# The context fold of a gated cross-attention and expert kernel: loads reordered, chunks converted by halves, jobs of two banks, V and u alternating with m

## Chip, core and metric

The kernel runs on one core of one Trainium2 chip. The metric is the device time of one launch in microseconds (us). TensorE (PE) multiplies, ScalarE (ACT) and VectorE (DVE) empty its PSUM banks, GpSimd (POOL) does side work, and SyncE's queue (SP) starts the DMAs.

## What is computed

```python
def reference(x, ctx, ...):          # x (4, 2048, 512), ctx (4, 77, 512), 16 heads of 64
    q = layernorm(layernorm(x)) @ w_q;  k, v = split(ctx @ w_kv)
    attn = softmax(q_h @ k_h.T / 8)                      # per batch and head, 77 keys
    x = x + tanh(g_xattn) * tanh(gate) * (concat(attn @ v_h) @ w_out + b_out)
    y = layernorm(x)                                     # then a gate picks 2 of 10 experts, 8 real
    return x + tanh(g_ffn) * sum_e w_e * (y @ expert_w[e] + expert_b[e])
```

Since the context is short, the kernel folds the weights with it before it touches `x`: per batch and head `m = w_q,h @ k_h.T / 8` (512 x 77) and `u = v_h @ w_out,h` (77 x 512). Attention over the tokens then needs only `z @ m`, a softmax and `p @ u`. Every float32 operand of a product is split in two float16 parts, `hi` and `lo`, and a product is three matmuls (hi hi, hi lo, lo hi).

## The kernel before

`fold_context` makes `m` and `u`; `attend` runs over 64 tiles of 128 tokens, `run_experts` over the expert lists. The change is in `fold_context` and in the small block ahead of it (L1970 to L1979), which loads the identity and ends with a barrier of all engines.

The fold is a sequence of jobs. A job is a group of matmuls into one PSUM bank (128 x 512 float32); then ACT writes the hi part to SBUF (L442), and DVE writes lo, which is the bank less the hi part, after ACT's hi is there (L493). Eight banks go round: job n may start when job n-8 has been emptied by both (`bank`, waits on `hi_ready` and `lo_ready`). ACT and DVE take the jobs in the order of PE. In order they are:

- 4 jobs that transpose the context (PE L342), 1 for the gate weights (L349);
- 8 jobs for K (L362), each 12 matmuls of 128 x 308, then 8 for V (L362), written to `v_block` by heads, so that each bank takes two evictions of 64 x 308;
- 8 jobs that transpose `w_q` (L371);
- 64 jobs for `m`: matmuls with 64 rows (L383), two heads side by side in the array, so 32 pairs of jobs, 6 matmuls each;
- 40 jobs for `u` (L401, with the bias L405), 53 matmuls of 512 columns per batch.

`w_kv` comes in four chunks of 1 MB, two for K and two for V. Each is split whole into hi (ACT L423) and lo (DVE L469) before PE may use it. ACT also makes the hi part of the two halves of `w_out` (L429) and POOL the lo part (L505, L507). Some layer-norm work for the first tiles (`measure`, L482, L487, L438) stands between the u jobs.

SP issues the loads in order: context, four small vectors, gate weights, `w_kv`, `w_q`, then the rest; last come the stores of `u` to DRAM (L325). `attend` begins after all engines have left the fold's block.

Of the kernel before, what the change touches and what calls it, by code (L numbers as in the profile page):

```python
# [70 lines left out]
W_STEP = COLS  # L71

# [14 lines left out]
class Rows:  # L87


    def __init__(self, stack, nc):  # L90
# [9 lines left out]
        self.u_stored = [sem(f"u_stored{i}") for i in range(8)]  # L100
# [26 lines left out]
def fold_context(nc, ident, wq, wkv, wout, b_out, gate, g_xattn, ctx, arena, m_all, u_dram, u_sb, table,  # L127
                 x_in, ln_gamma, ln_beta, gate_w, g_ffn, row):
    NB = 8
    US = 8  # L130
# [3 lines left out]
    MEASURED, NORMALIZED, SPLIT, TURNED, THIRD = 4, 10, 18, 26, 30  # L134
    C_SCALE, W16, K_SCALE = 16.0, 64.0, 16.0
# [4 lines left out]

    G0 = DT
    K0 = G0 + 1
    V0 = K0 + PAIRS
    WQ0 = V0 + PAIRS
    M0 = WQ0 + PAIRS
    NM = DT * HEADS
    U0 = M0 + NM
    NU = BATCH * KT
    CK = BATCH * KEYS
    HALVES = (slice(0, DH), slice(DH, P))  # L150
    with ExitStack() as stack:  # L151
# [7 lines left out]
        CHUNK = 2 * DT * D  # L159
        k_parts = arena[:, 0:2 * PAIRS * CK].rearrange("p (l m c) -> p l m c", l=2, m=PAIRS)  # L160
        at = [2 * PAIRS * CK] + [REGION + n * CHUNK for n in range(KV_CHUNKS - 1 + WQ_CHUNKS)]
        raws = [arena[:, a:a + CHUNK].bitcast(F32).rearrange("p (t n) -> p t n", t=DT) for a in at]
        raw_kv, raw_wq = raws[:KV_CHUNKS], raws[KV_CHUNKS:]
        at = REGION + (KV_CHUNKS - 1 + WQ_CHUNKS) * CHUNK
        kvw_parts = arena[:, at:at + KV_CHUNKS * CHUNK].rearrange("p (c l t n) -> p c l t n", c=KV_CHUNKS, l=2, t=DT)
        at += KV_CHUNKS * CHUNK
        ctxT = arena[:, at:at + 2 * DT * CK].rearrange("p (l t c) -> p l t c", l=2, t=DT)

        lent = u_sb[:].rearrange("p k l n -> p (k l n)")
        ctx_sb = lent[0:KEYS, 0:2 * BATCH * D].bitcast(F32).rearrange("p (b d) -> p b d", b=BATCH)  # L170
        gate_rows = lent[0:GATES, 2 * BATCH * D:2 * (BATCH + 1) * D].bitcast(F32)
        raw_wout = lent[:, 0:2 * PAIRS * D].bitcast(F32).rearrange("p (m n) -> p m n", m=PAIRS)

        v_block = sb("v_block", [P, 2, BATCH, COLS], F16)
        wout_parts = sb("wout_parts", [P, PAIRS, 2, D], F16)
        wq_parts = sb("wq_parts", [P, 2, PAIRS, D], F16)
        u_stage = wq_parts[:].rearrange("p l m n -> p (l m n)").rearrange("p (u l n) -> p u l n", u=US, l=2)
        fill = sb("fill", [P, FILL, 4])
        bias = sb("bias", [1, D])
        bias_parts = sb("bias_parts", [1, 2, D], F16)  # L180
        ones_row = sb("ones_row", [1, KEYS], F16)
# [15 lines left out]
        chunk_hi_ready = sem("chunk_hi_ready")  # L197
        chunk_lo_ready = sem("chunk_lo_ready")
# [10 lines left out]
        def by_head(to, part, m, a):  # L209

            h = 2 * m + a
            return to[HALVES[a], part, :, h * KEYS:(h + 1) * KEYS]

        def u_job(n):
            b, k = divmod(n, KT)
            return b, k, P if k < KT - 1 else LAST

        def staged(n):

            b, k, _ = u_job(n)  # L220
            if b == 0:
                return 0 if k == KT - 1 else None
            return n - KT + 1

        def job(n):


            bank = banks[n % NB]
            if n == G0:
                return [(row.gate_parts[:, :, 0, :], row.gate_parts[:, :, 1, :], row.gate_parts[:, :, 0, :],  # L230
                         bank[:, 0:DT * GATES].rearrange("p (t g) -> p t g", t=DT), G_SCALE)]
            if n < K0:
                return [(ctxT[:, 0, n], ctxT[:, 1, n], ctxT[:, 0, n], bank[:, 0:CK], C_SCALE)]
            if n < V0:
                m = n - K0
                return [(k_parts[:, 0, m], k_parts[:, 1, m], k_parts[:, 0, m], bank[:, 0:CK], K_SCALE / (C_SCALE * W16))]
            if n < WQ0:
                m = n - V0
                return [(by_head(v_block, 0, m, a), by_head(v_block, 1, m, a), by_head(v_block, 0, m, a),
                         bank[HALVES[a], 0:CK].rearrange("p (b j) -> p b j", b=BATCH), K_SCALE / (C_SCALE * W16))  # L240
                        for a in range(2)]
            if n < M0:
                m = n - WQ0
                return [(wq_parts[:, 0, m], wq_parts[:, 1, m], wq_parts[:, 0, m], bank[:], W16)]
            if n < U0:
                t, h = divmod(n - M0, HEADS)
                cols = slice(h * KEYS, (h + 1) * KEYS)
                hi = m_all[:, :, t, 0, cols]
                return [(hi, m_all[:, :, t, 1, cols], hi, bank[:, 0:CK].rearrange("p (b j) -> p b j", b=BATCH),
                         M_SCALE * DH ** -0.5 / (K_SCALE * W16))]  # L250
            _, k, rows = u_job(n - U0)
            q = staged(n - U0)
            to = u_sb[:, k] if q is None else u_stage[0:rows, q % US]
            return [(to[:, 0], to[:, 1], to[:, 0], bank[0:rows, :], u_gain[0:rows, :])]

        def u_pieces(n):

            b, k, rows = u_job(n)
            stage = u_stage[:, staged(n) % US]
            if b > 0:  # L260
                return [(stage[0:rows], u_dram[b, k * P:k * P + rows])]
            return [(stage[0:LAST, 0:1].broadcast_to([LAST, 2, D]), u_sb[0:LAST, k]),
                    (stage[0:ROOM, 1], u_sb[LAST:P, k, 0]),
                    (stage[ROOM:LAST, 1], u_sb[LAST:LAST_LO, k, 1])]
# [4 lines left out]

        def stage_free(engine, n):  # L270

            q = staged(n - U0) if n >= U0 else None
            if q is not None and q >= US:
                engine.wait_ge(u_stored[q % US], u_stores(q % US, q - US))
# [5 lines left out]
        def _(sp):  # L280
            def load_columns(to, src, c, signal):
                sp.dma_start(to, src[:, c * D:(c + 1) * D].rearrange("(t p) n -> p t n", p=P)).then_inc(signal, 16)

            sp.dma_start(ctx_sb[:], ctx.rearrange("b j d -> j b d")).then_inc(ctx_in, 16)
            sp.dma_start(gates[:, 0:1], gate.rearrange("(a b) -> a b", a=1).broadcast_to([P, 1])).then_inc(small_in, 16)
# [3 lines left out]
            sp.dma_start(gate_rows[:], gate_w).then_inc(gate_rows_in, 16)  # L289
            for c in range(KV_CHUNKS):  # L290
                load_columns(raw_kv[c], wkv, c, kv_in[c])
            for c in range(WQ_CHUNKS):
                load_columns(raw_wq[c], wq, c, wq_in[c])
            sp.wait_ge(product_ready, K0)
            for c in range(WOUT_CHUNKS):
# [5 lines left out]
                         fill[:].rearrange("p r w -> p (r w)").unsqueeze(1).broadcast_to([P, FILLS, FILL * 4]),  # L301
# [8 lines left out]
            for n in range(NU):  # L310
                if staged(n) is not None:
                    sp.wait_ge(hi_ready, U0 + n + 1)
                    sp.wait_ge(lo_ready, U0 + n + 1)
# [16 lines left out]
        def _(pe):  # L330
# [6 lines left out]

            pe.wait_ge(ctx_in, 16)
            for t in range(DT):
                out = bank(t)  # L340
                for b in range(BATCH):
                    last = pe.transpose(out[:, b * KEYS:(b + 1) * KEYS], ctx_sb[:, b, t * P:(t + 1) * P],  # L342
                                        ident[0:KEYS, 0:KEYS])
                last.then_inc(product_ready, 1)

            out = bank(G0)
            pe.wait_ge(gate_rows_in, 16)
            for t in range(DT):
                last = pe.transpose(out[:, t * GATES:(t + 1) * GATES], gate_rows[:, t * P:(t + 1) * P],  # L349
                                    ident[0:GATES, 0:GATES])  # L350
            last.then_inc(product_ready, 1)

            pe.wait_ge(hi_ready, DT)
            pe.wait_ge(lo_ready, DT)
            for m in range(2 * PAIRS):
                out = bank(K0 + m)
                c, col = divmod(m * P, D)
                pe.wait_ge(chunk_hi_ready, c + 1)
                pe.wait_ge(chunk_lo_ready, c + 1)
                for t in range(DT):  # L360
                    for wp, cp in PRODUCTS:
                        last = pe.matmul(out[:, 0:CK], kvw_parts[:, c, wp, t, col:col + P], ctxT[:, cp, t, :],  # L362
                                         start=(t == 0 and (wp, cp) == PRODUCTS[0]),
                                         stop=(t == DT - 1 and (wp, cp) == PRODUCTS[-1]))
                last.then_inc(product_ready, 1)
# [8 lines left out]
            for n in range(0, NM, 2):  # L374
                t, h = divmod(n, HEADS)
                m = h // 2
                if t == 0:
                    pe.wait_ge(hi_ready, WQ0 + m + 1)
                    pe.wait_ge(lo_ready, WQ0 + m + 1)
# [1646 lines left out]
```

## Time and profile before

| | us |
|---|---|
| median of 3 runs | 1410.46 (1410.23 to 1413.06) |
| the profiled execution, device time | 1406.35 |
| its span, first to last instruction | 1404.6 |
| the fold in it, to the first instruction of `attend` | 130.3 |

All engines of the fold run side by side, so a share of busy time says little; what counts is which engine the others wait for in each stage. Behind the fold PE is the busiest engine (93% of the span over all). The numbers of the next sections are times from the start of the span.

### The profile page before, as it was taken

Reading aid. Unit: us, or ns where it says so; the run is one execution under the profiler, and the core shown is the slowest. Engines: PE = TensorE matmul, PEld = TensorE weight load, DVE = VectorE, ACT = ScalarE, POOL = GpSimd, SP = SyncE. Lnnn points to the kernel's source line nnn. Section 1 sums busy time; section 2 is a strip of 40 time slices with the busy share of each in tenths; the row PEclk is TensorE's granted clock in tenths of the full one; section 3 lists DMA queues with packets and bytes.
Section 4 is the critical chain, followed back from the end, with each engine's and each line's share of the span. In section 5 each row is a group of like instructions: output and inputs, shape, how many; then the busy total and the mean of one; then the engine's idle time right before and its main releaser. Section 6 shows DMA issues by size and latency. Waiting matters only on the chain. (4 is left out here: it accounts for less than half of the span.)

```text
span 1404.6 us, 30397 instructions
## 1 busy us (share of the span) xinstructions
PE 1310.8 (93%) x7339; PEld 672.7 (48%) x7340; DVE 1107.7 (79%) x2855; ACT 760.3 (54%) x2781; POOL 695.2 (49%) x645
## 2 busy tenths in 40 slices
PE   5899999999999999999999999993998888999997
PEld 4433555555555555555555555541444444455443
DVE  3885888999999999999999999976566655666665
ACT  3865666656665666666656666652443333434332
POOL 1321233355446445545445545545666655666664
PEclk9999999999999999999999999996999999999999
DMA  8125788878977879987779877873455435677772
GB/s 286 66 94 172 164 194 195 183 183 215 235 183 178 192 186 224 215 189 184 187 176 245 209 181 178 185 173 114 120 146 139 142 132 179 215 243 233 231 228 94
DMA packets 413346, 255.90 MB, mean 182 GB/s; under 512 B 339155, under 2 KB 350483, under 8 KB 413125
## 3 DMA queue, kind: packets, MB, share of 16 engines
q1 hardware_dynamic: 385413, 180.63, 52.7%
q0 software_dynamic: 27840, 74.18, 16.7%
q8 instruction: 40, 0.66, 0.2%
q14 instruction: 53, 0.43, 0.1%
HBM read 111.61 MB, written 75.01 MB: 133 GB/s over the span
## 5 line engine op out<-in xcount | busy, mean ns | idle before, releaser
L839 PE MATMUL scores<-arena,zT 128*128 (+2 forms) x2304 | 414.8, 338 | 2.5 <-PEq L151 2.5
L954 ACT ACTIVATE expd<-scores,less 128x77 f32<-128x77 f32 x1024 | 317.9, 329 | 181.0 <-DVE less L1058 180.0
L854 PE MATMUL mix<-u_sb,pT 128*128 128x512 f16 x1728 | 383.5, 379 | 1.1 <-issue 0.6
L1806 PE MATMUL out_bank<-arena,expert_yT 128*128 x1440 | 336.5, 384 | 3.8 <-DVE token_out L1912 2.4
L839 PEld LDWEIGHTS scores<-arena,zT 128*128 128x128 f16 x2304 | 220.6, 98 | 169.4 <-issue 5.1
L854 PEld LDWEIGHTS mix<-u_sb,pT 128*128 128x128 f16 x1728 | 169.0, 98 | 198.2 <-issue 0.7
L1806 PEld LDWEIGHTS out_bank<-arena,expert_yT 128*128 128x128 f16 x1440 | 142.7, 99 | 152.6 <-issue 13.3
L954 ACT ACTIVATION_READ_ACCUMULATOR expd<-scores,less 128x1 f32 x1024 | 213.8, 209 | 0.0
L1831 ACT CAST expert_yT<-yT_bank 128x512 f16<-128x512 f32 x120 | 70.3, 586 | 221.3 <-PE yT_bank L1793 95.3
L1528 POOL DMA_INDIRECT table<-payload,row_i x128 | 159.1, 1243 | 59.8 <-issue 35.6
L1425 POOL TENSOR_TENSOR z_parts<-z,z_parts 128x512 f16<-128x512 f32 x62 | 71.8, 1157 | 192.6 <-ACT z_parts L945 192.6
L1919 DVE SCALAR_TENSOR_TENSOR result<-out_bank,slots,biased 128x512 f32<-128x512 f32 x120 | 90.1, 751 | 97.2 <-PE out_bank L1806 51.8
L1430 POOL TENSOR_TENSOR x_moments<-x_spread,minus_half 128x1 f32<-128x1 f32 x64 | 65.4, 1023 | 132.0 <-DVE x_spread L1093 125.8
L1884 DVE TENSOR_TENSOR expert_yT<-yT_bank,expert_yT 128x512 f16<-128x512 f32 x120 | 82.5, 688 | 55.9 <-issue 40.5
L1056 DVE TENSOR_REDUCE top<-scores 128x5 f32<-128x385 f32 (+1 forms) x192 | 111.1, 579 | 3.7 <-PE scores L839 3.6
L1793 PE MATMUL yT_bank<-ident,expert_y 128*128 128x128 f32 x480 | 75.7, 281 | 37.7 <-ACT expert_y L1839 27.5
L1730 POOL DMA_INDIRECT two_ring<-comb,token x66 | 73.3, 1111 | 57.1 <-DVE token_out L1912 23.3
L1066 DVE SCALAR_TENSOR_TENSOR expd<-expd,inverse 128x1232 f32<-128x1232 f32 x64 | 92.3, 1442 | 2.2
L1793 PEld LDWEIGHTS yT_bank<-ident,expert_y 128*128 128x128 f32 x480 | 56.2, 142 | 74.7 <-ACT expert_y L1839 47.4
L1074 DVE TENSOR_TENSOR p_parts<-expd,p_parts 128x1232 f16<-128x1232 f32 x64 | 91.8, 1434 | 0.0
L1751 POOL DMA_INDIRECT out_dram<-result,token_out x70 | 75.0, 1072 | 26.4 <-issue 17.2
L1730 POOL DMA_INDIRECT one_ring<-comb,token x50 | 58.2, 1164 | 46.4 <-DVE token_out L1909 28.6
(181 smaller groups left out, 1673.5 us busy)
## 6 DMA issues: line engine op xcount, KB each, us to landing
comb<-x_out SPq DMA_DIRECT2D x64, 512.0 KB, 3.2
x_ln<-in_x_dram SPq DMA_DIRECT2D x64, 256.0 KB
x_res<-in_x_dram SPq DMA_DIRECT2D x64, 256.0 KB
w_raw<-in_L_ffn_expert_w_dram SPq DMA_DIRECT2D x64, 128.0 KB, 2.3
u_dram<-wq_parts SPq DMA_DIRECT2D x27, 256.0 KB, 2.0
u_sb<-u_dram SPq DMA_DIRECT2D x6, 1024.0 KB, 7.5
arena<-in_L_xattn_w_kv_dram SPq DMA_DIRECT2D x4, 1024.0 KB, 11.9
slots<-table SPq DMA_DIRECT2D x150, 2.0 KB
```

The costliest lines, as they stand in the source:

```text
L839: last = pe.matmul(scores[s][k][:, 0:n], zT[:, s, zp, t, :], m, start=(t == 0 and (zp, mp) == PRODUCTS[0]), stop=(t == DT - 1 and (zp, mp) ...
L854: last = pe.matmul(mix[:], pT[:, s, pp, k, :], u_sb[:, k, up, :], start=(k == 0 and (pp, up) == PRODUCTS[0]), stop=False)
L954: last = act.activation(expd[:, s, h * KEYS:(h + 1) * KEYS], scores[s][k][:, at:at + KEYS], ACT.Exp, bias=less[:, s, h:h + 1], scale=1.0 / ...
L1056: dve.tensor_reduce(top[:, s, h0:h0 + nh], bank, AX_X, ALU.max).then_inc(top_ready, 1)
L1066: dve.scalar_tensor_tensor(e, e, P_SCALE, inverse[:, s].unsqueeze(2).broadcast_to([P, HEADS, KEYS]), ALU.mult, ALU.mult).then_inc(p_ready, 1)
L1074: dve.tensor_tensor(p_parts[:, 1, 0:COLS], expd[:, s, :], p_parts[:, 0, 0:COLS], ALU.subtract).then_inc(p_lo_ready, 1)
L1528: pool.indirect_dma_start(table, bass.IndirectOffsetOnAxis(ap=self.row_i[:, side, TOP_K * t + k:TOP_K * t + k + 1], axis=0), self.payload[ ...
L1730: pool.indirect_dma_start(to, None, source, bass.IndirectOffsetOnAxis(ap=rows, axis=0), bounds_check=source.shape[0] - 1, oob_is_err=False ...
L1793: last = pe.transpose(c.yT_bank[s][:, t, :], y[:, s, t * P:(t + 1) * P], ident[:])
L1806: last = pe.matmul(c.out_bank[s][:], yT[:, s, yp, t, :], w_of[:, bass.ds(e, 1), t, wp * D:(wp + 1) * D].rearrange("p a n -> p (a n)"), sta ...
L1884: dve.tensor_tensor(yT[:, s, 1], c.yT_bank[s][:], yT[:, s, 0], ALU.subtract).then_inc(c.y_lo_ready, 1)
L1919: dve.scalar_tensor_tensor(result[:, s, :], c.out_bank[buffer(s)][:], own, biased[:, buffer(s), :], ALU.mult, ALU.add).then_inc(c.result_r ...
```

## The change

- The identity's load and its conversion move into the fold's block, and the block ahead of it, with its barrier, is gone.
- SP issues identity, context, the two K chunks, both `w_q` chunks and the gate weights; then each V chunk when the raw buffer of a K chunk has been converted (`kvw_lo_ready`), then the four small vectors, `w_out` and the rest.
- A chunk of `w_kv` is converted in halves of 128 x 1024, and a projection waits for one half at a time.
- A job fills two banks: there are four slots of two banks (`NB` = 4). Job n waits for job n-4. One eviction takes 128 x 616 or 128 x 1024; a V job still takes four of 64 x 308 on each engine.
- The order is a list, `SEQ`: context, K, gates, `w_q`; then V job, four m jobs, four times; then u jobs, with one m job behind four of every five. An m job is one pair of heads, so there are 32; 16 stand with V and 16 with u.
- For m the scale has moved into `w_q`'s eviction, and DVE's lo is a plain subtraction (L562).
- ACT's steps between the jobs stand in `AFTER`: the conversions of V's chunks behind K's third job and `w_q`'s second, `w_out` behind `w_q`'s last and V's second, the tanh of the gates behind V's first.
- The u staging buffer has four slots of two tiles in memory of its own.

```diff
-    NB = 8
+    NB = 4
...
+    SEQ = [("ctx", n) for n in range(DT // 2)] + [("k", n) for n in range(TWOS)] + [("gates", 0)]
+    SEQ += [("wq", n) for n in range(TWOS)]
+    for n in range(TWOS):
+        SEQ += [("v", n)] + [("m", 4 * n + k) for k in range(4)]
+    for n in range(NU):
+        SEQ += [("u", n)]
+        if n % KD < 4:
+            SEQ += [("m", 4 * TWOS + n - n // KD)]
...
-        banks = [stack.enter_context(nc.psum_tensor(f"fold{i}", [P, 512], F32)) for i in range(NB)]
+        banks = [stack.enter_context(nc.psum_tensor(f"fold{i}", [P, 2, 512], F32)) for i in range(NB)]
...
+            for c in range(2, KV_CHUNKS):
+                sp.wait_ge(kvw_lo_ready, 2 * (c - 1))
+                load_columns(raw_kv[c], wkv, c, kv_in[c])
...
+            def project(m, out):
+                c, col = divmod(m * P, D)
+                for h in range(2):
+                    pe.wait_ge(kvw_hi_ready, 2 * c + h + 1)
+                    pe.wait_ge(kvw_lo_ready, 2 * c + h + 1)
...
+        AFTER = {("ctx", DT // 2 - 1): [("kvw", 0), ("kvw", 1), ("kvw", 2), ("kvw", 3)], ("k", 2): [("kvw", 4), ("kvw", 5)],
+                 ("wq", 1): [("kvw", 6), ("kvw", 7)], ("wq", 3): [("wout", 0)], ("v", 0): [("gains", 0)],
+                 ("v", 1): [("wout", 1)]}
...
+                    if what == "m":
+                        last = dve.tensor_tensor(lo, sums, hi, ALU.subtract)
...
-        with nc.Block() as block:
-            @block.sync
-            def _(sp):
-                sp.dma_start(ident[:], identity).then_inc(ident_in, 16)
```

Three places show the moved order. First SP's queue at the start, before:

```order
L1973 DMA ident<-in_identity_dram 128x128
L1970 UNCONDITIONAL_BRANCH
L279 UNCONDITIONAL_BRANCH
L284 DMA u_sb<-in_ctx_dram 77x4x512
L285 DMA gates<-in_L_xattn_gate_dram 128x1
L286 DMA gates<-in_g_xattn_dram 128x1
L287 DMA gates<-in_g_ffn_dram 128x1
L288 DMA bias<-in_L_xattn_b_out_dram 1x512
L289 DMA u_sb<-in_L_ffn_gate_w_dram 10x512
L282 DMA arena<-in_L_xattn_w_kv_dram 128x4x512 x4
L282 DMA arena<-in_L_xattn_w_q_dram 128x4x512 x2
```

The same place after:

```order
L299 DMA ident<-in_identity_dram 128x128
L300 DMA u_sb<-in_ctx_dram 77x4x512
L297 DMA arena<-in_L_xattn_w_kv_dram 128x4x512 x2
L297 DMA arena<-in_L_xattn_w_q_dram 128x4x512 x2
L305 DMA u_sb<-in_L_ffn_gate_w_dram 10x512
L297 DMA arena<-in_L_xattn_w_kv_dram 128x4x512 x2
```

The context and K's two chunks (the first two of `in_L_xattn_w_kv`) now stand directly behind the identity, without the block's end between them, and V's chunks behind `w_q`.

Next ACT from K's last jobs to m, before (`arena` holds the parts of K and m, L423 converts a chunk, L429 `w_out`):

```order
L442 ACTIVATE arena<-fold 128x308 x4
L423 ACTIVATE arena<-arena 128x2048
L442 ACTIVATE v_block<-fold 64x4x77 x16
L442 ACTIVATE wq_parts<-fold 128x512 x8
L442 ACTIVATE arena<-fold 128x4x77 x8
L429 ACTIVATE wout_parts<-u_sb 128x4x512
```

After (L473 converts half a chunk, L478 `w_out`, L482 and L483 the gates and the bias):

```order
L502 ACTIVATE wq_parts<-fold 128x1024 x2
L473 ACTIVATE arena<-arena 128x1024 x2
L502 ACTIVATE wq_parts<-fold 128x1024 x2
L478 ACTIVATE wout_parts<-u_sb 128x4x512
L502 ACTIVATE v_block<-fold 64x4x77 x4
L482 ACTIVATE tanhs<-gates 128x3
L483 ACTIVATE bias_parts<-u_sb 1x512
L502 ACTIVATE arena<-fold 128x2x4x77 x4
L502 ACTIVATE v_block<-fold 64x4x77 x4
L478 ACTIVATE wout_parts<-u_sb 128x4x512
L502 ACTIVATE arena<-fold 128x2x4x77 x4
```

V's sixteen evictions in a row have become four groups of four between m's, and two halves of a chunk, two of `w_q`'s evictions and half of `w_out` stand ahead of the first.

Last PE from V to the first u tiles, before:

```order
L362 MATMUL fold<-arena 128x308 x192
L371 MATMUL fold<-ident,arena 128x128 x32
L383 MATMUL fold<-arena,wq_parts 128x308 x192
L401 MATMUL fold<-wout_parts,v_block 128x512
L405 MATMUL fold<-bias_parts,ones_row 77x512 x2
L401 MATMUL fold<-wout_parts,v_block 128x512 x5
```

After (L375 projects K and V, L392 transposes `w_q`, L401 is m, L422 u):

```order
L375 MATMUL fold<-arena 128x308 x96
L383 MATMUL fold<-ident,u_sb 128x10 x4
L392 MATMUL fold<-ident,arena 128x128 x32
L375 MATMUL fold<-arena 128x308 x24
L401 MATMUL fold<-arena,wq_parts 128x308 x24
L375 MATMUL fold<-arena 128x308 x24
L401 MATMUL fold<-arena,wq_parts 128x308 x24
```

The 192 projections in one piece are now 96 for K, then four pieces of 24 for V with 24 matmuls of m, four pairs of heads, between them.

## Rows read from the trace of the kernel before

**Rows 1.** Stretches of the fold: length, busy us (instructions) per engine, PEclk, DMA share, GB/s.

```profile
core 0: us, PE busy (x) PEld busy (x) DVE busy (x) ACT busy (x) POOL busy (x), PEclk, DMA share, GB/s
18.90:32.90 14.00, 13.97 (x97) 9.93 (x98) 7.66 (x9) 4.96 (x9) 0.00 (x0) 1.00 1.05 386
32.90:45.45 12.55, 12.55 (x98) 9.32 (x96) 8.88 (x15) 8.06 (x16) 0.00 (x0) 1.00 0.74 244
45.45:49.00 3.55, 3.55 (x34) 3.43 (x32) 2.89 (x7) 3.30 (x8) 0.00 (x0) 1.00 0.01 2
49.00:76.65 27.65, 19.05 (x194) 8.45 (x192) 25.81 (x64) 26.43 (x68) 18.86 (x4) 0.94 0.00 1
76.65:127.80 51.15, 51.15 (x214) 17.62 (x212) 35.38 (x58) 28.36 (x44) 3.94 (x5) 1.00 0.44 156
```

**Rows 2.** Timeline of PE: start, length, engine, line, operation, count, [idle before it, who ended it].

```profile
8.77 2.31 PE L342 MATMUL fold<-ident,u_sb 77*128 77x77 f32 x16 [8.77 <-DMA u_sb<-in_ctx_dram]
...
18.93 26.70 PE L362 MATMUL fold<-arena 128*128 128x308 f16 x192 [6.33 <-DVE arena L469]
...
52.58 3.74 PE L383 MATMUL fold<-arena,wq_parts 64*128 64x308 f16 x30 [0.63 <-DVE wq_parts L493]
...
76.18 0.57 PE L383 MATMUL fold<-arena,wq_parts 64*128 64x308 f16 x6 [0.20 <-DVE arena L493]
76.68 0.39 PE L401 MATMUL fold<-wout_parts,v_block 128*128 128x512 f16 x1
```

**Rows 3.** Timeline of ACT, columns as in Rows 2.

```profile
12.35 1.32 ACT L442 ACTIVATE arena<-fold 128x308 f16<-128x308 f32 x4
...
14.55 1.91 ACT L423 ACTIVATE arena<-arena 128x2048 f16<-128x2048 f32 x1 [0.79 <-DMA arena<-in_L_xattn_w_kv_dram]
17.28 1.91 ACT L423 ACTIVATE arena<-arena 128x2048 f16<-128x2048 f32 x1 [0.81 <-DMA arena<-in_L_xattn_w_kv_dram]
...
44.09 0.86 ACT L442 ACTIVATE v_block<-fold 64x308 f16<-64x308 f32 x2 [0.71 <-PE fold L362]
45.66 0.87 ACT L442 ACTIVATE v_block<-fold 64x308 f16<-64x308 f32 x2 [0.71 <-PE fold L362]
46.56 4.03 ACT L442 ACTIVATE wq_parts<-fold 128x512 f16<-128x512 f32 x8
...
83.81 1.33 ACT L442 ACTIVATE u_sb<-fold,u_gain 128x512 f16<-128x512 f32 x2 [0.61 <-PE fold L401]
```

**Rows 4.** Timeline of DVE, columns as in Rows 2.

```profile
12.48 0.68 DVE L463 SCALAR_TENSOR_TENSOR bias_parts<-bias,bias_parts 1x512 f16<-1x512 f32 x1 [0.29 <-ACT bias_parts L419]
...
16.49 2.29 DVE L469 SCALAR_TENSOR_TENSOR arena<-arena 128x2048 f16<-128x2048 f32 x1 [1.69 <-ACT arena L423]
...
46.56 0.97 DVE L493 SCALAR_TENSOR_TENSOR v_block<-fold,v_block 64x308 f16<-64x308 f32 x2 [0.60 <-ACT v_block L442]
47.56 4.87 DVE L493 SCALAR_TENSOR_TENSOR wq_parts<-fold,wq_parts 128x512 f16<-128x512 f32 x8
...
62.07 17.05 DVE L493 SCALAR_TENSOR_TENSOR arena<-fold,arena 128x308 f16<-128x308 f32 x44 [0.92 <-ACT arena L442]
...
127.84 1.51 DVE L493 SCALAR_TENSOR_TENSOR wq_parts<-fold,u_gain,wq_parts 128x512 f16<-128x512 f32 x2 [0.76 <-ACT wq_parts L442]
```

**Rows 5.** Timeline of SP's DMA issues, columns as in Rows 2.

```profile
0.81 0.39 SPq L1973 DMA_DIRECT2D ident<-in_identity_dram  x1
3.53 0.37 SPq L284 DMA_DIRECT2D u_sb<-in_ctx_dram  x1
...
130.30 0.36 SPq L785 DMA_DIRECT2D gate_bias<-in_L_ffn_gate_b_dram  x1
```

**Rows 6.** Short stretches of PE: length, busy us (matmuls), PEclk, DMA share, GB/s.

```profile
19.00:21.50 2.50, 2.50 (x11) 1.00 1.05 388
23.00:25.50 2.50, 2.50 (x21) 1.00 1.05 388
49.05:52.40 3.35, 1.71 (x19) 1.00 0.01 2
52.50:55.80 3.30, 3.22 (x26) 0.50 0.00 0
```

**Rows 7.** Line L362 (K and V): count, shortest, median and longest in ns, first and last start.

```profile
L362 PE MATMUL fold<-arena x192: 292/294/463, 18.9 to 45.3; 128*128 128x308 f16 x192
```

More of the change, by code:

```diff
@@ L207, in fold_context @@
         table_clear = sem("table_clear")
[L209 to L216, printed above, removed]
         def staged(n):
-            b, k, _ = u_job(n)
+            b, j = divmod(n, KD)
             if b == 0:
[L222 to L254, printed above, removed]
@@ new lines, in staged, with head_of, job @@
+                return 0 if j == KD - 1 else None
+            return n - KD + 1
+        def head_of(to, h):
+            return to[:, :, h * KEYS:(h + 1) * KEYS]
+        def job(what, n):
+            bank = banks[AT[what, n] % NB]
+            keys = bank[:, :, 0:CK]
+            two = slice(2 * n, 2 * n + 2)
+            if what == "ctx":
+                return [(ctxT[:, 0, two], ctxT[:, 1, two], keys, C_SCALE)]
+            if what == "k":
+                return [(k_parts[:, 0, two], k_parts[:, 1, two], keys, K_SCALE / (C_SCALE * W16))]
+            if what == "gates":
+                return [(row.gate_parts[:, :, 0, :], row.gate_parts[:, :, 1, :],
+                         bank[:, 0, 0:DT * GATES].rearrange("p (t g) -> p t g", t=DT), G_SCALE)]
+            if what == "wq":
+                return [(wq_parts[:, 0, two], wq_parts[:, 1, two], bank[:], WQ_SCALE)]
+            if what == "v":
+                return [(head_of(v_block[half, 0], 4 * n + 2 * k + a), head_of(v_block[half, 1], 4 * n + 2 * k + a),
+                         bank[half, k, 0:CK].rearrange("p (b j) -> p b j", b=BATCH), V_SCALE / (C_SCALE * W16))
+                        for k in range(2) for a, half in enumerate(HALVES)]
+            if what == "m":
+                t, m = divmod(n, PAIRS)
+                hi, lo = (m_all[:, :, t, part, m * PAIR_KEYS:(m + 1) * PAIR_KEYS].rearrange("p b (a j) -> p a b j", a=2)
+                          for part in range(2))
+                return [(hi, lo, keys.rearrange("p a (b j) -> p a b j", b=BATCH), 1.0)]
+            q = staged(n)
+            to = u_sb[:, two] if q is None else u_stage[:, q % US]
+            return [(to[:, :, 0], to[:, :, 1], bank[:], u_gain[:])]
@@ new lines, in _ @@
+                if what == "gains":
+                    act.wait_ge(small_in, 64)
+                    act.activation(tanhs[:], gates[:], ACT.Tanh).then_inc(tanh_ready, 1)
+                    act.mul(bias_parts[:, 0], bias[:], W16).then_inc(bias_hi_ready, 1)
+                    continue
+                if what == "v" and n == 0:
+                    act.wait_ge(v_clear, 1)
+                if what == "m" and n == 0:
+                    act.wait_ge(kvw_lo_ready, 2 * KV_CHUNKS)
+                if what == "u":
+                    if n == 0:
+                        act.wait_ge(gain_ready, 1)
+                    if n == SPLIT:
+                        for i in range(2):
+                            act.wait_ge(row.affine_done, i + 1)
+                            act.copy(row.z_parts[:, i, 0, :], row.z[:, i, :]).then_inc(row.z_hi_ready, 1)
+                    q = staged(n)
+                    if q is not None and q >= US:
+                        act.wait_ge(u_stored[q % US], u_stores(q % US, q - US))
@@ L442, in _ @@
+                act.wait_ge(product_ready, AT[what, n] + 1)
+                for hi, lo, sums, scale in job(what, n):
                     last = act.activation(hi, sums, ACT.Copy, scale=scale)
```

366 lines of the change are left out of this document (191 added, 175 removed).

## Prediction

> **What bounds the fold now.** I read the stretches first [rows 1], then the timelines of the four engines [rows 2 to 5], then PE's pace in short stretches [rows 6]. PE idles until 18.93, waiting first for the context's load and at last for DVE's lo part of W_kv's first chunk [rows 2]. From then on it works without a gap through K (14.0 us), V (12.55 us), w_q (3.55 us) and u (51.15 us): in all four, busy time equals length [rows 1]. The exception is m: 27.65 us long, PE busy for 19.05 by modelled ends, while DVE and ACT are busy for 25.8 and 26.4 [rows 1]. There DVE sets the pace, 44 evictions of 308 columns in 17.05 us, 0.39 each [rows 4]. So an edit can gain in two places: before 18.93, and the slack of PE in m. The evictions of V have slack too, since ACT takes 0.86 for a V job and waits 0.71 for the next [rows 3].
>
> The profiled execution took 1406.35 us, about 4 us below the median of the runs shown (1410.46). I add up the difference within that execution and put it onto the median.
>
> **Prices.** ACT empties 308 columns in 0.33 (1.32 for 4) and 512 in 0.50 (4.03 for 8), so 0.85 ns per column: 616 columns 0.59, 1024 columns 0.94; for u, which takes 0.67 per 512, 1.1 [rows 3]. DVE: 0.39 and 0.61, so 1.08 ns per column, 616 columns 0.72 and 1024 columns 1.16, for u (0.75 per 512) 1.3 [rows 4]. Two-bank evictions aren't in this trace; they lie between one and two of the single ones, and I take the slope. A V job of two banks keeps its four pieces of 64 x 308: ACT 4 x 0.43 = 1.73, DVE 4 x 0.485 = 1.94 [rows 3, 4]. A projection of 12 matmuls takes 1.57 (ACT's starts at 44.09 and 45.66 [rows 3]), so a V job 3.14. Signals: the last V matmul ends at 45.63 [rows 2] and ACT starts at 45.66 [rows 3]; as a matmul's end lies 0.16 behind the moment when the next could start (0.29 long [rows 7], 1.57 / 12 = 0.13 apart), 0.2 goes from PE to ACT, 0.03 from ACT to DVE. DVE's last w_q eviction ends at 52.43 [rows 4] and PE starts m at 52.58 [rows 2]: 0.15 from DVE to PE. An m job costs PE 0.50, the distance from the last one's start to u's first [rows 2].
>
> **The start.** SP issued the context at 3.53, behind the identity's block; now right behind the identity, at 0.81 + 0.39 = 1.20 [rows 5]. It was there 5.24 after its issue [rows 2, 5], so now at 6.45. The transposes take 2.31: 8.75. W_kv's first chunk stands next in the queue, and one such chunk came 2.73 behind the other [rows 3]: 9.2. ACT is through with the context's last eviction at about 9.5 and converts half a chunk in 1.91 / 2 = 0.96, DVE in 2.29 / 2 = 1.15 [rows 3, 4], and a signal: K begins at 11.8 instead of 18.93, **7.1 us earlier**. Bounds: 11.0, if the context lands sooner for want of the small vectors, and 13.3, if the identity and context hold the chunk back by 1.5. The chunks for V, issued later, land some 2.73 apart after w_q's two and the gates, by about 23; K and w_q cover that, as they cover the gates' tanh, now needed by the first u. K itself stays at 14.0, its first dozen matmuls still at half pace (11 in 2.5 us against 21 [rows 6]): it ends at 25.8. The gates (about 0.6) and w_q (3.55) follow: PE is ready for V at 30.0.
>
> **V with half of m.** This is the step that decides. With four slots, the V job of a turn holds its slot until ACT and then DVE have been through all four pieces, for `hi_ready` is raised by the last piece only. The fourth m job of the turn needs the slot of that V job, and the next V job needs the slot of the turn's first m job, whose eviction is queued behind V's on both engines. So a turn is a ring: V on PE 3.14, signal 0.2, ACT 1.73, DVE 0.03 + 1.94, DVE's first m 0.03 + 0.75, signal 0.15: **8.0 us**, while PE has only 3.14 + 4 x 0.50 = 5.1 of work. The first turn is longer, since ACT has four evictions of w_q (3.8), two half chunks (1.9) and half of w_out (1.91, as a chunk [rows 3]) from about 27.5 on: V's pieces start at 35.1, DVE has them at 38.8, then the bias's 0.68 [rows 4], m's 0.75 and the signal: the second V begins at 40.4, a turn of 10.4. In the second, the other half of w_out delays m's hi by 0.5: 8.5. With 8.0 twice the stage is 34.9 us and u begins at 64.9. Before, V and all of m took 12.55 + 27.65 = 40.2 [rows 1]; now 34.9 and, inside u, 16 x 0.50 = 8.0: **2.7 us more**. The interleaving gives nothing back at full clock, for DVE no longer works through a row of evictions: V's chain, ACT then DVE, is bare in each turn.
>
> **u and the end.** u's own matmuls stay, 51.15 [rows 1]; per pair of tiles PE has 2.5 of u and 0.5 of m, DVE 1.3 and 0.7, so PE is the bound, and the m jobs only add their 8.0. PE ends at 64.9 + 51.15 + 8.0 = 124.1, before at 127.8. Then follow 0.2, ACT's 1.1, DVE's 1.3, the 0.95 that lay between DVE's end at 129.35 [rows 4] and `attend`'s first issue at 130.30 [rows 5], and a second store's issue, 0.4 [rows 5]: 128.0 instead of 130.3. Nothing behind the fold is touched. **At full clock the sum is -2.3 us** (-7.1 start, +0.6 gates, +2.7 V and m, 0 for u, +1.5 end).
>
> **The clock.** The stretch 49.05 to 52.40, in which PE ran three m jobs and waited between them, was followed by 3.3 us at a granted 0.50, that is 1.2 GHz, with 26 matmul records where PE never stopped [rows 6]; after that the grant was 1.00 again. It cost little there, since DVE was the bound. In the new stage PE waits in each turn for about 3 us of 8, bunched behind the third m job with one short m job in it, and for longer in the first turn (from 33.5 to 40 with less than 2 us of work). That is as idle as the stretch that brought 0.50, and what then runs at half pace is the next V job, which lies on the ring. Each such stretch costs up to half of 3.3 us, 1.65. None is the lower bound, five (the w_q jobs' end and u's first too) the upper, 0 to 8.3; I take four, one per turn, **+6.6 us**, because each wait is like the row.
>
> The Trainium skill bears on this in "TensorE: Matmul & The Clock Gate", section "A second HAM failure mode: psum-queue depth-cycling": a kernel that cycled through PSUM banks paused between groups of matmuls often enough for the clock to fall and come back again and again. By that rule the time is my forecast, without it the first rival. The trace agrees once, at 52.5, with 0.50.
>
> Sum: -2.3 + 6.6 = +4.3. That is 1410.7 for the profiled execution and **1414.8** on the median.
>
> **Rivals.**
> 1. The clock stays up. For it: behind 57 PE waited in m too, and the mean grant of the stage is 0.94, one fall in 27.65 us [rows 1]. Against it: those waits are 0.20 long [rows 2], the new ones several us. Time: 1410.46 - 2.3 = 1408.2.
> 2. PE sets the pace of the V stage, as the change's order would have it: the evictions of V and m hide behind matmuls, four turns of 5.1. It decides if the pieces of V leave ACT and DVE side by side, or the slots suffice. Then the stage is 20.6 instead of 34.9, 14.3 less, no wait is long enough for the clock: -16.6, 1393.9. Against it: one slot per V job and the counting of `hi_ready`.
> 3. V's pieces go through faster, at the full-height rates of 0.33 and 0.39 [rows 3, 4] instead of 0.43 and 0.485, since two banks alternate: 0.8 less per turn, 3.2 in all: 1411.6, or 1405.0 if the clock stays up.
> 4. The loads don't come sooner: W_kv's chunk lands 2.7 later, since three transfers share the queue at the start; K begins at 14.5: 1417.5.
>
> **How the numbers follow.** Chances: forecast 0.47, rival 1 0.26, rival 2 0.07, rival 3 0.13 (0.08 with the falls), rival 4 0.07. A measurement of this kernel can tell about 0.2%, 2.8 us, from no change. Slower by more: most of the forecast (0.40) and rival 4: 0.47. Same: the rest of the forecast (three falls, +2.7), rival 3 with falls, most of rival 1: 0.32. Faster: rival 2, rival 3 without falls, the lower part of rival 1: 0.21. The range runs from rival 1 and 3 at full clock with an early start, 1404.0, to five falls and a late K, 1418.5; it leaves out rival 2 and the tails, some 0.14.
>
> **What would show it.** PE's first K matmul near 11.8; V's four jobs 8 us apart or more, with PE waiting for DVE's `v_block` ahead of each turn's last m job; granted 0.50 in three or four stretches between 35 and 75; u's first matmul at 65 (full clock) to 72; PE's last u matmul near 124 + 6. If the V jobs are 5 us apart, or the grant stays 1.00 throughout, the forecast is wrong.

## The result, and the profile after

The changed kernel takes 1418.39 us (median of 10 runs, 1414.36 to 1421.64), the kernel before on the same chip 1409.81 (10 runs, 1404.55 to 1414.99). The ratio is **1.0062, 95% interval 1.0044 to 1.0081**: 8.6 us slower, at least 6.2 and at most 11.4. The forecast was slower by 4.3; the sign held, the size came out double. The profiled execution has a span of 1410.3 us (before 1404.6), and its page begins:

```profile
span 1410.3 us, 30170 instructions
## 1 busy us (share of the span) xinstructions
PE 1315.5 (93%) x7339; PEld 673.3 (48%) x7340; DVE 1105.9 (78%) x2797; ACT 753.3 (53%) x2724; POOL 695.3 (49%) x645
```

The timeline of PE of the changed kernel, which answers to [rows 2] (columns as there):

```profile
11.79 14.45 PE L375 MATMUL fold<-arena 128*128 128x308 f16 x96 [3.07 <-DVE arena L525]
...
30.07 3.31 PE L375 MATMUL fold<-arena 128*128 128x308 f16 x24
...
40.46 6.01 PE L375 MATMUL fold<-arena 128*128 128x308 f16 x24 [1.07 <-ACT arena L502]
...
50.34 0.57 PE L401 MATMUL fold<-arena,wq_parts 64*128 64x308 f16 x6 [2.58 <-issue]
51.84 3.31 PE L375 MATMUL fold<-arena 128*128 128x308 f16 x24 [0.93 <-ACT arena L502]
...
59.04 0.57 PE L401 MATMUL fold<-arena,wq_parts 64*128 64x308 f16 x6 [2.61 <-DVE v_block L564]
59.83 4.89 PE L375 MATMUL fold<-arena 128*128 128x308 f16 x24 [0.22 <-issue]
...
69.41 0.38 PE L422 MATMUL fold<-wout_parts,v_block 128*128 128x512 f16 x1 [0.22 <-DVE arena L562]
...
134.84 20.61 PE L910 MATMUL scores<-arena,zT 128*128 128x462 f16 x108 [3.97 <-PEq L161]
155.28 2.97 PE L925 MATMUL mix<-u_sb,pT 128*128 128x512 f16 x13
```

K begins at 11.79 instead of 18.93. The four V jobs (L375 with x24) begin 10.39, 11.38 and 7.99 us apart, and u begins 9.58 after the last. In each turn PE waits some 2.6 us ahead of the last m job (L401). The second and the fourth V job take 6.01 and 4.89 instead of 3.31. u begins at 69.41 instead of 76.68, and yet `attend` (L910) begins at 134.84, where it began at 130.34. The ring itself stands in the timelines of ACT and DVE, whose rows answer to [rows 3] and [rows 4]. First ACT:

```profile
33.18 1.93 ACT L478 ACTIVATE wout_parts<-u_sb 128x2048 f16<-128x2048 f32 x1
34.98 1.73 ACT L502 ACTIVATE v_block<-fold 64x308 f16<-64x308 f32 x4
...
55.18 1.73 ACT L502 ACTIVATE v_block<-fold 64x308 f16<-64x308 f32 x4 [2.54 <-PE fold L375]
```

and DVE:

```profile
36.74 1.95 DVE L564 SCALAR_TENSOR_TENSOR v_block<-fold,v_block 64x308 f16<-64x308 f32 x4 [1.15 <-ACT v_block L502]
...
56.95 1.95 DVE L564 SCALAR_TENSOR_TENSOR v_block<-fold,v_block 64x308 f16<-64x308 f32 x4 [3.10 <-ACT v_block L502]
```

V's last projection of the third turn ends, ACT works for 1.73, then DVE for 1.95, one behind the other, and only then does PE get a slot. The clock of these stretches, with PE's busy time, answers to [rows 6] (columns as in [rows 1]):

```profile
core 0: us, PE busy (x) PEld busy (x) DVE busy (x) ACT busy (x) POOL busy (x), PEclk, DMA share, GB/s
40.50:46.40 5.90, 5.90 (x24) 3.31 (x24) 1.98 (x3) 0.00 (x0) 4.15 (x2) 0.53 0.02 7
46.50:51.80 5.30, 1.83 (x24) 0.95 (x23) 2.77 (x6) 5.20 (x8) 1.52 (x1) 1.00 0.00 0
51.90:55.10 3.20, 3.20 (x26) 2.19 (x27) 1.95 (x3) 0.74 (x2) 3.20 (x1) 1.00 0.00 0
59.90:64.60 4.70, 4.70 (x24) 2.82 (x23) 1.94 (x3) 0.44 (x1) 0.00 (x0) 0.66 0.00 0
69.50:73.40 3.90, 3.90 (x10) 0.99 (x10) 1.93 (x3) 0.42 (x1) 0.00 (x0) 0.56 0.02 4
134.90:138.20 3.30, 3.30 (x9) 1.25 (x10) 1.67 (x5) 0.00 (x0) 2.42 (x9) 0.50 0.69 156
```

The grant is about half in the second V job, in the fourth, and at the start of u, and it is 0.50 in a place of which the prediction did not speak: the first 3.3 us of `attend`, behind a wait of 3.97. In stretches of the trace: at 39.2 for 6.8 us, at 59.7, 69.9 and 134.8 for 3.4 each.

### The profile page after: what moved, and what is told of

Read it like the earlier page. It is cut to its first block and busy times, and to the rows that moved or that the text cites. A ratio compares the mean times of both kernels' runs of the same rounds, so it can differ in the third digit from the quotient of the medians.

```text
span 1410.3 us, 30170 instructions
## 1 busy us (share of the span) xinstructions
PE 1315.5 (93%) x7339; PEld 673.3 (48%) x7340; DVE 1105.9 (78%) x2797; ACT 753.3 (53%) x2724; POOL 695.3 (49%) x645
## 5 line engine op out<-in xcount | busy, mean ns | idle before, releaser
L910 PE MATMUL scores<-arena,zT 128*128 (+2 forms) x2304 | 414.8, 338 | 4.0 <-PEq L161 4.0
L910 PEld LDWEIGHTS scores<-arena,zT 128*128 128x128 f16 x2304 | 220.6, 98 | 170.8 <-issue 6.5
L1864 PE MATMUL yT_bank<-ident,expert_y 128*128 128x128 f32 x480 | 75.9, 281 | 37.6 <-ACT expert_y L1910 25.8
## 6 DMA issues: line engine op xcount, KB each, us to landing
w_raw<-in_L_ffn_expert_w_dram SPq DMA_DIRECT2D x64, 128.0 KB, 2.3
```

Of the source, the lines that this page charges most:

```text
L910: last = pe.matmul(scores[s][k][:, 0:n], zT[:, s, zp, t, :], m, start=(t == 0 and (zp, mp) == PRODUCTS[0]), stop=(t == DT - 1 and (zp, mp) ...
L1864: last = pe.transpose(c.yT_bank[s][:, t, :], y[:, s, t * P:(t + 1) * P], ident[:])
```

## The experiments

Each ratio is that of a kernel to the kernel before on the same chip; chips differ (medians of the kernel before: 1398.24, 1407.96, 1408.24, 1409.81), so times of different chips are not compared. Places within the fold are compared across chips.

**The changed kernel again**, unedited, so that its profile is not one execution.

> The changed kernel as it is, once more. The first profile showed 4.5 us more up to the first issue of the next stage and 1.2 us more behind it, the ten timed runs 8.6 us more. Theory A: the fold costs more in most executions than in the one profiled, since the clock's falls come at other places in each; then this profile's fold ends later than 134.8, and the rest stays near 1275. Theory B: what lies behind the fold became slower by 3 to 4 us; then the fold ends near 134.8 here and the rest is above 1277. Theory C: noise of the kernel before; then the ratio of this run's rounds comes out near 1.004.

1408.37 to 1398.24: 1.0063 [1.0035, 1.0091]. The loss repeats. PE in the changed kernel's second execution, the first V job and the end:

```profile
30.82 3.31 PE L375 MATMUL fold<-arena 128*128 128x308 f16 x24
...
137.13 21.42 PE L910 MATMUL scores<-arena,zT 128*128 128x462 f16 x108 [3.97 <-PEq L161]
158.38 2.97 PE L925 MATMUL mix<-u_sb,pT 128*128 128x512 f16 x13
```

This time the low grants came at 39.7 and 70.4 (6.8 us each) and 53.4 (3.4), so where they fall varies, and again at the start of `attend` (135.3, 6.8 us). That is the expectation's theory A for the fold, which ends 2.3 us later here.

**The kernel before, twice more.** Two further executions of the unedited kernel before, whose profile had been a single one.

> The kernel before, unchanged, for its profile on this chip. Theory A (the profile of the kernel before that I started from was a slow fold): its fold ends earlier here, at 128 to 129.5 instead of 130.3, so that the true difference of the folds is 6 us or more. Theory B (something behind the fold is faster in the kernel before): the fold ends at 130.3, and the part from the next stage's first matmul to the end of its last is 819.3 or less, against 819.5 to 822 in the five profiles with the new fold.

> The kernel before, unchanged, a second profile on the same chip, to see how far its stages scatter. Theory A: the fold ends at 128 to 130.3, by where the clock falls in m. Theory B: 130.3 again.

PE in the first and then in the second of them, as in [rows 2]:

```profile
130.91 18.97 PE L839 MATMUL scores<-arena,zT 128*128 128x462 f16 x108 [2.54 <-PEq L151]
149.72 4.48 PE L854 MATMUL mix<-u_sb,pT 128*128 128x512 f16 x20
```

```profile
130.82 18.97 PE L839 MATMUL scores<-arena,zT 128*128 128x462 f16 x108 [2.54 <-PEq L151]
149.63 4.70 PE L854 MATMUL mix<-u_sb,pT 128*128 128x512 f16 x21
```

The folds end at 130.9 and 130.8, so both theories of an earlier end fail. From the first score to the first product with u (the first tile below) they need 18.8 us, at full clock. The profile that the prediction was made from shows 20.5 there (130.34 to 150.83), with its clock at 0.50 for 3.4 us from 131.0. So behind a wait of 2.54 the clock fell in one execution of three, and the given profile was that one. Behind 3.97 it fell in every execution of the changed kernel.

**All of V first.** The turns are undone, the rest of the change stays.

```diff
-    for n in range(TWOS):
-        SEQ += [("v", n)] + [("m", 4 * n + k) for k in range(4)]
+    SEQ += [("v", n) for n in range(TWOS)] + [("m", n) for n in range(4 * TWOS)]
```

> The changed kernel with one thing undone: the four V jobs stand in a row again, then the first sixteen m jobs, then u with the other sixteen. My theory (V's eviction, ACT then DVE, lies bare in a ring of slots in each turn, and the clock falls in the waits): V follows itself at PE's pace, some 3.2 us apart as soon as ACT has caught up, the sixteen m jobs go at DVE's 0.73 each, u's first matmul at about 56 us instead of 69.4, the first issue of the next stage at 121 to 123 instead of 134.8, so 12 to 13 us below the changed kernel and about 8 below the kernel before. Rival (four slots of two banks are too few in any order): V and m take some 39 us as now, u begins at 66 or later, no gain over the changed kernel beyond 3 us.

1393.37 to 1398.24: 0.9950 [0.9925, 0.9976], so 0.5% faster than the kernel before, and 15.0 us faster than the changed kernel on the same chip (1408.37). PE:

```profile
31.19 12.75 PE L374 MATMUL fold<-arena 128*128 128x308 f16 x96
...
48.09 9.21 PE L400 MATMUL fold<-arena,wq_parts 64*128 64x308 f16 x78 [1.41 <-ACT arena L501]
57.39 0.38 PE L421 MATMUL fold<-wout_parts,v_block 128*128 128x512 f16 x1
```

V runs through in 12.75, and u begins at 57.39, 12.75 earlier than the 70.14 of the changed kernel's second execution; `attend` begins 15.9 earlier (121.23 for 137.13), since u's stage has no low grant here. The interleaving of V with m costs more than the whole loss; loads, halves and jobs of two banks are a gain without it. Two low grants are left up to the first tile: at 47.4, in m, for 3.4 us, and at the start of `attend`, from 119.2 for 6.8; that tile took 21.2.

**Two m jobs per V job.** Three jobs to a turn, which four slots can hold; the other m jobs go between those of u.

```diff
-        SEQ += [("v", n)] + [("m", 4 * n + k) for k in range(4)]
+        SEQ += [("v", n), ("m", 2 * n), ("m", 2 * n + 1)]
+    rest = [("m", n) for n in range(2 * TWOS, 8 * TWOS)]
...
-        SEQ += [("u", n)]
-        if n % KD < 4:
-            SEQ += [("m", 4 * TWOS + n - n // KD)]
+        SEQ += [("u", n)] + [rest.pop(0) for _ in range(2 if n % KD == 1 else 1)]
```

> The changed kernel with two m jobs behind each V job instead of four; the other 24 stand with u. My theory: with three jobs a turn and four slots, the next V job no longer needs a slot whose eviction is queued behind the last V, the ring is open, and turns 2 to 4 are 4.2 to 4.8 us apart instead of 8.7 to 9.6; u begins at about 52.5, the next stage at 119 to 121, some 14 us below the changed kernel and 10 below the kernel before. Rival (taking turns between V and m as such costs the time, by switching between matmul shapes and eviction shapes): turns stay near 8 us less two m jobs, 7 us, u begins at 60 and gains little, since u grows by 4 us.

1396.05 to 1398.24: 0.9977 [0.9954, 1.0000]. PE:

```profile
29.62 3.31 PE L374 MATMUL fold<-arena 128*128 128x308 f16 x24
...
35.25 3.31 PE L374 MATMUL fold<-arena 128*128 128x308 f16 x24 [0.56 <-issue]
...
40.72 3.31 PE L374 MATMUL fold<-arena 128*128 128x308 f16 x24
...
44.85 3.32 PE L374 MATMUL fold<-arena 128*128 128x308 f16 x24
...
52.25 0.59 PE L421 MATMUL fold<-wout_parts,v_block 128*128 128x512 f16 x1 [2.97 <-DVE v_block L563]
```

The turns shrink to 5.6, 5.5 and 4.1. V's evictions are the same as before; so it was not their price that set 8.0, but that the next V job had to wait for them. u begins 17.9 earlier than in the changed kernel (70.14). Of this, only some 12 us reach the end, since u now has more m jobs in it, and since the wait of 2.97 ahead of u was followed by 6.8 us at half clock. Expected were 14 below the changed kernel and 10 below the kernel before; the second came to some 3, with no change at the edge of the interval.

**The clock kept up in the turns.** Repeated products fill PE's waits in each turn: an m job is summed up again, from its first product, and gives the same result.

```diff
+                times = {0: 2 if n == 0 else 1, 1: 2 if n == 1 else 1, 2: 7, 3: 3 if n < 12 else 1}[n % 4] if n < 16 else 1
-                for wp, kp in PRODUCTS:
+                for wp, kp in PRODUCTS * times:
```

> The changed kernel with the third m job of each V turn multiplied seven times over instead of once and some neighbours two or three times, with the same result: PE then works through most of the waits of the V stage, the slots and evictions stay as they are. My theory of the clock: the granted clock stays at 1.00 through the V stage, the second and fourth V job take 3.3 us again instead of 6.0 and 4.9, u begins near 64 instead of 69.4, and the next stage at about 129 instead of 134.8. Rival (the clock is no cause; the ring alone is): u begins at 69 as now or later, since PE has 12 us more work.

1400.71 to 1398.24: 1.0012 [0.9988, 1.0036]. PE's V jobs and first u, and below them the V stage and the u stage as windows:

```profile
30.24 3.31 PE L375 MATMUL fold<-arena 128*128 128x308 f16 x24
...
40.63 3.31 PE L375 MATMUL fold<-arena 128*128 128x308 f16 x24 [0.32 <-issue]
...
49.29 3.31 PE L375 MATMUL fold<-arena 128*128 128x308 f16 x24
...
56.49 1.35 PE L402 MATMUL fold<-arena,wq_parts 64*128 64x308 f16 x18 [0.26 <-DVE v_block L565]
57.78 3.32 PE L375 MATMUL fold<-arena 128*128 128x308 f16 x24
...
65.80 0.38 PE L423 MATMUL fold<-wout_parts,v_block 128*128 128x512 f16 x1 [0.22 <-DVE arena L563]
```

```profile
30.10:65.80 35.70, 33.64 (x388) 23.25 (x386) 23.87 (x38) 24.25 (x40) 18.89 (x4) 1.00 0.27 90
65.90:125.50 59.60, 59.60 (x308) 20.05 (x307) 42.25 (x51) 31.86 (x38) 3.94 (x5) 1.00 0.38 133
```

The grant is 1.00 from V to u's last product, and the ring is still there: 10.39, 8.66, 8.49 and 8.02. That is the ring at full clock, but for 0.5 in the third turn: there the repeated products make the last m job (L402) 1.35 long, where it takes 0.57 in the changed kernel, whose own third turn, without a fall, is 7.99. `attend` begins at 129.63, against 134.84 and 137.13 with the falls. Its first tile still took 21.4 us, its clock being at 0.50 from 128.0 for 6.8 us, behind the unchanged wait of 3.97.

**Work in the last wait.** PE gets 14 products whose results nobody reads, into the free bank behind the last u.

```diff
+            rest = bank(len(SEQ))
+            for _ in range(14):
+                pe.matmul(rest[:, 0, :], wq_parts[:, 0, 0, 0:P], wout_parts[:, 0, 0, :], start=True, stop=True)
```

> The changed kernel with 14 matmuls of 512 columns behind PE's last u matmul, into a free slot that nobody reads; nothing else. In the two profiles of the changed kernel PE waits 4.0 us there, 2.5 us in the one of the kernel before, and the clock stood at 0.50 for 3.4 and 6.8 us around the first tiles of the next stage. Theory: this wait costs a part of what the timed runs show beyond the fold; the granted clock is 1.00 as the next stage begins, and the stretch from its first matmul to its last is 1 to 2 us shorter than the 819.5 and 820.6 seen. Rival: the clock there matters to nobody, since the first tile waits for softmax anyway; that stretch stays at 819.5 or more.

PE at the start of `attend`:

```profile
136.60 18.97 PE L913 MATMUL scores<-arena,zT 128*128 128x462 f16 x108 [0.95 <-PEq L161]
155.41 4.91 PE L928 MATMUL mix<-u_sb,pT 128*128 128x512 f16 x22
```

The wait shrinks to 0.95 and the first tile to 18.8 us. One run, 1412.45, beside a median of 1407.96; it tells the place and not the total, as the fold had low grants for 17 us in it (u from 71.17).

**Both at once**: the repeated products in the turns and the 14 at the end, with the changed kernel's order, slots and evictions.

> The changed kernel with both fillers: the m jobs multiplied several times over in the waits of the V stage, and 14 matmuls that nobody reads behind the last u matmul. Slots, evictions, loads and order are those of the change. My theory (the clock is what made the change slow, in the V stage, in u's first jobs and in the next stage's first tile): granted 1.00 from K to the end of attention, u begins at 65.8, the next stage at 129.6, its sixth tile 73.5 us later, as in the kernel before at its best; 1 to 2 us below the kernel before, and about 9 below the changed kernel, ratio 0.998 to 1.000. Rival (something else behind the fold costs 2 to 3 us): ratio 1.002 or more although the clock stays up.

1409.72 to 1408.24: **1.0008 [0.9990, 1.0026]**. PE:

```profile
131.40 18.97 PE L914 MATMUL scores<-arena,zT 128*128 128x462 f16 x108 [0.95 <-PEq L161]
150.21 5.13 PE L929 MATMUL mix<-u_sb,pT 128*128 128x512 f16 x23
```

With the clock at 1.00 from V to the end of `attend`, the loss is gone, and so is any gain. The ratio falls between what the theory and the rival expected, and `attend` begins 1.8 later than expected, as K took 15.62 in this execution and V began at 32.00. This separates the two halves of the account: what the clock cost (1.0062 or 1.0063 against 1.0008, some 0.55%, 7.7 us), and the rest of the change, which adds up to nothing that can be measured. Most of the 0.55% comes with the repeated products alone (1.0012); what the 14 at the end add, 1.0012 to 1.0008, lies within the intervals, so the price of the last wait is read from traces only. And the filled kernels are not the changed one in all else: the last tile of `attend` (its products with u begin at 945.45) comes behind a wait of 2.97 (2.49 with the repeated products alone), where the changed kernel waits 0.75 and 1.01 and the kernel before 0.46 and 0.47. Why stays open.

**The small vectors first.** The four small loads and the gates' rows stand ahead of K's chunks again.

```diff
...
+            sp.dma_start(bias[:], b_out.rearrange("(a d) -> a d", a=1)).then_inc(small_in, 16)
+            sp.dma_start(gate_rows[:], gate_w).then_inc(gate_rows_in, 16)
             for c in range(2):
...
```

> The changed kernel with one part undone: the four small vectors and the gate weights stand ahead of the weights' chunks in SP's queue again. My theory (the loads' order brings part of the 7.1 us, since the small vectors hold the queue): the first chunk lands about 3 us later, K begins near 14.7 instead of 11.79 and u near 73 instead of 69.4 to 71.2. Rival (the 7.1 us come from the block's end alone): K begins within 0.5 us of 11.8.

```profile
14.83 15.03 PE L374 MATMUL fold<-arena 128*128 128x308 f16 x96 [6.39 <-DVE arena L524]
```

That is PE's first K row: 14.83 instead of 11.79. So the order of the loads brings some 2 to 3 of the 7.1 us (K began at 11.66 to 12.77 in the executions with the new order), and what else the change does to the start the other 4. The single run, 1422.83, is no total either.

**What would beat both.** The turns of three jobs, the products in the last wait, and the first batch of u waiting only for the V jobs that it reads.

```diff
-                    if n == 0:
-                        pe.wait_ge(hi_ready, AT["v", TWOS - 1] + 1)
-                        pe.wait_ge(lo_ready, AT["v", TWOS - 1] + 1)
+                    if n < KD:
+                        needed = min(TWOS - 1, ((2 * n + 2) * P - 1) // KEYS // 4)
+                        pe.wait_ge(hi_ready, AT["v", needed] + 1)
+                        pe.wait_ge(lo_ready, AT["v", needed] + 1)
```

> The kernel with two m jobs behind each V job, with two things more: a u job of the first batch waits only for the V job whose heads it reads, not for all four, and PE fills the time behind its last u matmul with 14 matmuls into a free slot that nobody reads. My theory: the wait of 3 us ahead of u (2.97 in the run before) and the half clock behind it go, u begins at 49 to 50 instead of 52.25, the next stage at 116 to 118 instead of 123.1, at a granted 1.00; 13 us below the kernel before up to there. In time, if the 3 us that the new fold seems to lose behind its end come from the clock at that place, -11 to -13 us (ratio 0.991 to 0.992); if they come from elsewhere, -9 (0.9935). Rival (DVE is the bound of u with 24 m jobs in it): u begins as early but ends as before, no gain beyond 2 us over the two-m kernel.

1399.72 to 1407.96: 0.9923 [0.9899, 0.9948]. u begins at 51.12 and `attend` at 119.10, both later than expected, by about the 1.7 us by which V begins later than in the profile with two m jobs alone (31.33 and 29.62). No stretch from V to the end of `attend` has a low grant. K, however, takes 15.16:

```profile
12.34 15.16 PE L374 MATMUL fold<-arena 128*128 128x308 f16 x96 [3.07 <-DVE arena L528]
```

In the first two stretches of 2.5 us it runs 10 and 11 matmuls, in the next two 21 each. That is half pace, though the profile's grant reads 1.00 in all four, as it does in the first row of [rows 6]. Then, on top, 16 transposes of the identity in PE's wait ahead of K:

```diff
+                        for _ in range(16):
+                            pe.transpose(banks[3][:, 0, 0:P], ident[:], ident[:])
```

> The fastest version so far (two m jobs behind each V, u waiting only for the V job it reads, a filler behind u) with a filler at the start as well: 16 transposes of the identity into a free slot while PE waits for the first chunk's parts. My theory: the first K job no longer runs at 1.2 GHz, K ends 1.6 us sooner, u begins at 49.5 instead of 51.1, the next stage at 117.5; 13 to 14 us below the kernel before up to there, ratio 0.991. Rival: the clock does not come up from so short a stretch, or ACT's queue ahead of V swallows the gain; then as before, 0.9923.

1394.19 to 1408.24: **0.9915 [0.9893, 0.9936]**. PE:

```profile
9.05 3.62 PE L438 MATMUL fold<-ident 128*128 128x128 f32 x16
12.47 13.17 PE L374 MATMUL fold<-arena 128*128 128x308 f16 x96
...
49.25 0.38 PE L421 MATMUL fold<-wout_parts,v_block 128*128 128x512 f16 x1
...
117.22 18.97 PE L915 MATMUL scores<-arena,zT 128*128 128x462 f16 x108 [0.34 <-PEq L160]
```

K takes 13.17, where it took 15.16 without them, and the first product with u stands at 136.03 instead of 137.91. The ratios of the two versions, whose intervals overlap, do not tell these 1.9 us apart.

## Why the prediction was right in sign and wrong in size

**What held.** K begins at 11.79 (11.8 forecast) and ends at 26.2 (25.8); rival 4 falls. The second V begins at 40.46 (40.4), and the first and third turns are 10.39 and 7.99 (10.4 and 8.0). V's four pieces take ACT 1.73 and DVE 1.95 (1.73 and 1.94), which ends rival 3. PE's own work does not set the pace, which ends rival 2, and the turns of three jobs show that the slots do. The end held too: 3.97 from the last product to `attend`, forecast 3.95. That K's start fits to 0.01 is chance: in the eight executions with the new loads and nothing in PE's first wait it lies between 11.66 and 12.77.

**The falls in the fold** came to what was forecast, and rival 1 fell. With the repeated products `attend` begins 99.4 behind the first V job (30.24 to 129.63), 98.9 without the 0.5 of the filler. In the two executions of the changed kernel it was 104.8 (30.07 to 134.84) and 106.3 (30.82 to 137.13): the falls cost 5.9 and 7.4, in the mean 6.6, the forecast 6.6. But they did not come one to a turn. The first execution had 13.6 us at half clock in the fold, the second 17.0; in each 6.8 of it lay around the second V job, and the rest in the third or the fourth turn and at u's start. In the first execution the second turn went from 8.66 to 11.38 for 6.8 us at half clock, and the fourth from 8.02 to 9.58 for 3.4. The Trainium skill's "TensorE: Matmul & The Clock Gate", section "A second HAM failure mode: psum-queue depth-cycling", which the prediction weighed, describes this kind of loss, a clock that comes and goes with pauses between groups of matmuls; the trace agrees, with grants of 0.53, 0.66 and 0.56 in the rows above, means of stretches that are at 0.50 for the most part.

**What failed** is the sentence "Nothing behind the fold is touched", and with it the term of the clock, which I ended at the fold's end. I had worked out myself that the two-bank evictions lengthen PE's wait ahead of `attend`, from 2.54 to 3.95, and priced it at +1.5 as time only. But here the wait also went with the clock of what follows it. Behind 3.97 the first tile took 20.4 and 21.3 us in the two executions of the changed kernel; with PE at work in that wait 18.8. The kernel before had 20.5 in the profile that I read, and 18.8 in the other two: the very place was disturbed in the one execution I had, so it looked as if there were nothing to lose. On the mean of these executions that is 20.9 against 19.4, **+1.5**.

**A mis-sized term** comes on top: the sum at full clock, -2.3. In the two executions of the changed kernel V begins at 30.4 in the mean, and 98.9 later, at 129.3, `attend` would begin at full clock, against a mean of 130.7 in three executions of the kernel before: **-1.3**. The forecast had 128.0. Of the difference, 0.4 lie ahead of V (30.0 forecast), 0.2 in V's stage, in its second turn, and 0.7 behind it (63.8 from the first u product to `attend` instead of 63.1). What lies ahead of V is K, which I kept at 14.0: in the eight executions it took 14.1 to 15.6, as more or less of its opening runs at half pace, and V began at 30.8 in the mean. The kernel before is itself 0.4 later than in the one profile, which leaves 1.0. The timed runs do not settle this term: without a low grant the change stands at 1.0008, which is +1.1 us, -1.4 to +3.7, but that version also has the filler's 0.5 and the longer wait at the last tile in it.

Up to the first product with u the changed kernel is at 156.8 (mean of 155.28 and 158.38) and the kernel before at 150.1 (mean of 150.83, 149.72 and 149.63): **+6.8**, as -1.3 + 6.6 + 1.5. At the last tile of `attend` it is +7.2 (mean of 948.30 and 951.67 against 943.57, 942.46 and 942.36), so the rest of `attend` adds 0.4. The timed loss is 8.6, 6.2 to 11.4. The remaining 1.4 lie inside the interval. Whether the experts' stage behind it is slower stays open: from that tile to the end three executions of the kernel before took 461.0, 465.7 and 467.8 us, so single profiles cannot show 1.4 us there. Of the 4.3 us by which the forecast fell short, 1.5 are thus the first tile's clock, 1.0 the sum at full clock, and 1.8 are not explained.

That the clock is what makes the change slow is shown: the version with the same order, slots and evictions but without a low grant is at 1.0008 [0.9990, 1.0026]. What that interval leaves, up to 0.26%, is not shown to be the clock. That the ring is what makes room for the low clock, and takes what the earlier start brings, is shown by undoing it: 0.9950 with V in one row.

## What to carry to other kernels

Count a round of jobs against the slots: with five jobs to a turn and four slots, each turn waited for its longest eviction from end to end (8.0 us), and with three jobs it did not (5.6 to 4.1), at the same evictions. Price every wait of TensorE twice, once as time and once as the clock of what runs behind it, and do so at the boundary to the next stage as well, where a longer last eviction was booked here as 1.5 us of time and cost, by the traces, as much again in clock. And read the place that a change touches in more than one execution: a clock that falls in one of three hides what the change will make the rule.

## What the runs showed that was not expected

A wait of 2.54 us ahead of `attend` was followed by 0.50 in one execution of three and one of 3.97 in all five executions of the four kernels that had it (the changed one twice, the small vectors first, all of V first, the clock kept up in the turns), as was one of 3.47 in the kernel with turns of three jobs. Waits of 0.95 and 0.34 were not, in four kernels.

Transposes kept the clock up. In [rows 1] it stays at 1.00 through the 3.55 us of `w_q`'s transposes, V's first job right behind them ran at full pace (3.31 in the changed kernel), and 3.62 us of identity transposes ahead of K brought K from 15.16 to 13.17. The Trainium skill says in "TensorE: Matmul & The Clock Gate", section "Part 4: PE-mode transpose", that the full rate does not engage for transposes; these float32 transposes differ from that, by the 13.17.
